# A graph network's first pass: six of a panel's ten row-tile pairs made on chip, four loaded (were five and five)

### What is the reference?

```
x:   (5120, 64) f32        adj: (5120, 5120) f32

e   = concat(pu0*pu1 * (diag_u*x_u @ W_u) + x_u,          # 2048 user rows
             pi0*pi1 * (diag_i*x_i @ W_i) + x_i)          # 3072 item rows
h   = adj @ (adj.T @ e)
L0  = (h - mean) * rsqrt(var + 1e-5) * ln_gamma + ln_beta + x
x1  = layernorm(x + L0)

hid = tanh(concat([x1, t], axis=1) @ W1 + b1)
XB  = x1 @ B.T
L1  = hid @ W2 + b2 + adj @ XB - sum(adj, axis=1, keepdims=True) * XB
out = layernorm(x1 + L1)
```

### Which lines change?

One more pair of each panel is made and one less loaded; the order in which TensorE takes them, the host's copy of the loaded rows and the places of the piece loads follow.

```diff
-MADE = [(0, 0), (0, 2), (2, 0), (2, 2), (4, 0)]
+MADE = [(0, 0), (0, 2), (2, 0), (2, 2), (4, 0), (4, 2)]
 LOADED = [(c, t) for c in range(CHUNKS) for t in (0, 2) if (c, t) not in MADE]
 MADES = len(MADE)
 LOADS = len(LOADED)
@@
-TAKEN = [("loaded", 0), ("made", 0), ("loaded", 1), ("made", 1), ("loaded", 2),
-         ("made", 2), ("loaded", 3), ("made", 3), ("loaded", 4), ("made", 4)]
+TAKEN = [("loaded", 0), ("made", 0), ("made", 1), ("loaded", 1), ("made", 2),
+         ("made", 3), ("loaded", 2), ("made", 4), ("loaded", 3), ("made", 5)]
 SECOND_AFTER = [0, 1, 1, 1, 1, 1, 1, 1, 1, 2]
@@
                     for m in range(LOADS):
                         load_rows(k, u, m)
-                        for c in ahead[m:m + 1]:
+                        for c in ahead[m:m + 1] if m < LOADS - 1 else ahead[m:]:
                             load_piece(k + (u + 1) // SLOTS, (u + 1) % SLOTS, c)
```

### What did one profiled run look like?

How to read it: one execution, slowest core, us unless ns; L and a number is a source line. 1 busy time by engine, 2 the same in 40 slices (tenths; PEclk the granted TensorE clock), 3 DMA queues, 4 the chain that set the end, 5 groups by cost and what they waited for, 6 DMA issues and landing times.

```text
span 638.3 us, 11064 instructions
## 1 busy us (share of the span) xinstructions
PE 593.0 (93%) x3485; PEld 258.6 (41%) x3485; DVE 346.6 (54%) x829; ACT 285.0 (45%) x699; POOL 275.7 (43%) x648
## 2 busy tenths in 40 slices
PE   5469999999999999999999999999999999999974
PEld 5234444444444444444444445334432233333321
DVE  3867898667777766867766875376720000000026
ACT  2656766766667666666666666211112300000012
POOL 0557897665666666666666666000000000003304
PEclk9789999999999999999999999999999999999998
DMA  8999999999999999999999992089999799999992
GB/s 314 422 415 416 417 417 415 418 417 416 415 417 419 417 419 417 416 418 416 417 419 417 418 408 79 1 337 423 421 420 421 289 412 420 421 424 420 421 423 94
DMA packets 41649, 244.59 MB, mean 383 GB/s; under 512 B 4624, under 2 KB 5008, under 8 KB 18448
## 3 DMA queue, kind: packets, MB, share of 16 engines
q1 hardware_dynamic: 41616, 244.20, 93.3%
HBM read 242.87 MB, written 1.31 MB: 383 GB/s over the span
## 4 chain that ended last, share of the span: by engine, by line
DMA 48%; PE 44%; SPq 4%; ACT 1%; DVE 1%; issue 1%; DVEq 0%
DMA scratch<-in_adj_rows 43%; PE acc L775 20%; PE acc L715 9%; PE bank_a L686 5%; DMA ring<-in_adj 4%; PE bank_v L686 4%; SPq L298 3%; PE acc L828 2%; PE bank_y L660 1%; PE bank_v L653 1%; PE bank_y L817 1%; PE bank_v L817 1%; ACT e_ht L514 1%; ACT e_ht L495 0%; PE bank_a L653 0%
## 5 line engine op out<-in xcount | busy, mean ns | idle before, releaser
L379 POOL COPY scratch<-scratch 32x256 f32<-32x256 f32 x600 | 239.6, 399 | 142.6 <-PE bank_v L686 52.2
L439 ACT COPY scratch<-scratch 32x256 f32<-32x256 f32 x600 | 241.4, 402 | 77.7 <-PE bank_v L686 32.4
L715 PE MATMUL acc<-ring,y_sb 128*64 128x512 f32 x800 | 201.7, 593 | 0.4 <-ACT y_sb L452 0.4
L775 PE MATMUL acc<-ring,scratch 128*64 128x512 f32 x800 | 177.3, 594 | 4.0 <-DMA ring<-in_adj 3.4
L563 DVE STREAM_TRANSPOSE scratch<-ring 128x1024 f32<-128x1024 f32 x100 | 124.4, 1245 | 89.4 <-ACT scratch L439 54.0
L571 DVE COPY scratch<-scratch 32x256 f32<-32x256 f32 x400 | 165.4, 413 | 6.0 <-PE bank_a L686 1.2
L686 PE MATMUL bank_v<-scratch,e_ht 128*64 128x256 f32 x800 | 106.1, 389 | 13.4 <-DMA scratch<-in_adj_rows 11.6
L686 PE MATMUL bank_a<-scratch,e_ht 128*64 128x256 f32 x800 | 106.2, 387 | 5.7 <-DMA scratch<-in_adj_rows 4.0
L775 PEld LDWEIGHTS acc<-ring,scratch 128*64 128x64 f32 x800 | 58.1, 137 | 114.8 <-issue 106.4
L686 PEld LDWEIGHTS bank_v<-scratch,e_ht 128*64 128x64 f32 x800 | 54.5, 138 | 86.6 <-DMA scratch<-in_adj_rows 41.2
L686 PEld LDWEIGHTS bank_a<-scratch,e_ht 128*64 128x64 f32 x800 | 54.2, 137 | 80.9 <-DMA scratch<-in_adj_rows 36.4
(11 more groups left out here) (71 smaller groups left out, 184.5 us busy)
## 6 DMA issues: line engine op xcount, KB each, us to landing
ring<-in_adj SPq DMA_DIRECT2D x180, 1024.0 KB, 15.6
scratch<-in_adj_rows SPq DMA_DIRECT2D x100, 512.0 KB, 13.7
xrow<-in_x SPq DMA_DIRECT2D x1, 1280.0 KB, 5.5
out_rows<-xrow SPq DMA_DIRECT2D x5, 256.0 KB, 2.0
columns_sb<-in_columns SPq DMA_DIRECT2D x1, 181.5 KB, 5.4
matrices_sb<-in_matrices SPq DMA_DIRECT2D x1, 128.0 KB, 5.4
lines_sb<-in_lines SPq DMA_DIRECT2D x1, 66.5 KB, 7.2
```

The lines of the kernel that those rows point to most:

```text
L379: last = nc.gpsimd.tensor_copy(quadrant_column(made_pair(n), r, q), quadrant_column(blocks_of(n), q, r))
L439: last = nc.scalar.copy(quadrant_column(made_pair(n), r, q), quadrant_column(blocks_of(n), q, r))
L715: last = pe.matmul(acc[h * D:(h + 1) * D, c, :], y_sb[:, f * D:(f + 1) * D], piece(u, c, f, h), start=False, stop=False, skip_group_check= ...
L775: last = pe.matmul(acc[h * D:(h + 1) * D, c, :], weights[:, f * D:(f + 1) * D], piece(u, c, f, h), start=(first and f == 0), stop=False, s ...
```

### How fast was the old version?

| | us |
|---|---|
| time, median of 3 runs | 641.29 (640.23 to 641.81) |
| the profiled execution's own time | 640.1 |
| span of its profile | 638.3 |
| TensorE matmuls busy | 593.0 (93%) |
| VectorE busy | 346.6 (54%) |
| ScalarE busy | 285.0 (45%) |
| GpSimd busy | 275.7 (43%) |
| bytes moved | 244.59 MB, 383 GB/s |

### Did it help?

Slower: a run takes 0.64% more time than it did.

| | before | after |
|---|---|---|
| time, median, us | 641.31 (640.23 to 641.81) | 644.84 (644.48 to 645.18) |
| ratio, 95% interval | | 1.0064 (1.0052 to 1.0076) |
| span of the profile, us | 638.3 | 642.7 |
| bytes moved, MB | 244.59 | 234.13 |
| VectorE / ScalarE / GpSimd busy, us | 346.6 / 285.0 / 275.7 | 400.3 / 333.5 / 322.4 |

What follows compares the result with a forecast made beforehand. TensorE with a short wait, no longer the transfers, was to bound pass 1: 2 us over nineteen panels plus 1 to 2 us from the first panel, 641.3 - 3.5 = 637.8 us, range 631 to 643 us.

Steps and rivals of the forecast that it cites:

- Transfers stop setting the pace: Pass 1: dropping one 512 KB load per panel cuts transfers from 18.8 to 17.6 us, so another engine sets the pace.
- The new wait for the fourth made pair: Each pass 1 panel: TensorE waits some 0.45 us for the fourth made pair, making the period about 18.7 us.
- The pair's own path: After the y copy: ScalarE's copies to 3.2 us, two transpose-and-copy rounds of 5.8 us, fourth made pair ready at 9.1 us.
- TensorE's own panel: Pass 1: ten positions at 1.77 us, with y sum and double second product, make about 18.3 us without waits.
- The gain per steady panel: Pass 1 panels after the first: period 0.1 us shorter, 2 us over nineteen panels.
- The first panel gives 1 to 2 us: First panel of pass 1: no longer held by a fifth load, it gains 1 to 2 us.
- The way to the other side: Copying engines slow one another or ScalarE is late: wait 0.8 us, period 19.1, kernel about 645 us; chance of slower 0.19.

### Why was the prediction wrong?

The prediction was 637.8 us, faster than before; the kernel took 644.84 us, slower.

**What made it slower: GpSimd's ten additions, left out of the sum.** GpSimd adds x to itself and then beta, in ten operations of 1.04 and 1.27 us, behind ten made pairs in a row, in the third and fourth panels of pass 1. The prediction listed what TensorE, VectorE and ScalarE do in a panel and treated all panels alike; it had no term for GpSimd. With an addition behind it, a made pair costs GpSimd 3.74 to 3.98 us. With five made pairs a panel that was 38.6 us in the two panels together, which last 37.7 us, and it stayed hidden; with six it is 43.8 us, and the two panels took 20.91 and 22.78 us instead of 18.84 and 18.82. That is 6.0 us. With the additions spread over ten panels and nothing else altered, the changed kernel took 637.95 us beside 640.23 us before: 2.3 us faster instead of 3.5 us slower, and both panels were back at 18.74 us. Spread in the same way in the kernel before, they changed nothing (640.42 us beside 640.23 us). The page of before had it in view: GpSimd stood at 8 and 9 tenths in the slices from 64 to 96 us, and mostly at 6 in the steady state.

Within those two panels the additions also hold VectorE up: its four copies take 2.2 to 2.5 us with an addition of x + x and 2.72 us with one of beta, against 1.80 us in the fullest ordinary stretch, and end only 0.1 to 0.2 us behind the addition. TensorE's waits there ended with these copies: for the product at 88.75 us GpSimd had placed its share by 87.20, VectorE by 88.70. Neither engine had a pause from pair to pair. GpSimd's own copies and addition fill the 3.98 us, while VectorE would need 3.05 us with copies of 1.80 us; that GpSimd's time alone would hold the pace is worked out from this and was not tried. The Trainium skill, "SBUF — State Buffer", section "SBUF: two separate sides", says that GpSimd and VectorE share a pair of ports: a GpSimd operation, or a VectorE operation in a mode with two ports (which an f32 copy from SBUF to SBUF is, by the same section), keeps the pair for its whole length if it starts first, while the other waits. The late end of the copies agrees with that, with 2.72 against 1.80 us, but no run here took the additions and the port apart.

**Transfers stop setting the pace: right.** The forecast was that 7.34 MB a panel instead of 7.86 MB would free TensorE from the loads. A loaded pair landed 6.7 us after its issue (13.7 before), and the 49.4 us that TensorE's weight loads had waited for loaded pairs between 100 and 340 us were gone.

**The new wait for the fourth made pair: right in place, too small.** It was put at 0.45 us a panel behind the y copy, ScalarE's copies and two rounds of VectorE; the trace shows 0.71 us. The pair's own path was sized well: ready 9.1 us into the panel by forecast, 9.15 us in the trace (237.23 to 246.38). What was off is TensorE's way there. Where pairs are ready, one first product follows the next after 1.72 us; the forecast took 1.77 us for every place, from a gap behind a product of 1.08 us, and products of that length stand behind a wait or a y sum. TensorE's own panel was so put at 18.3 us and is 18.0, and by as much as it comes sooner it waits longer. Thus the period did not depend on the slip: 18.7 us was forecast, 18.72 us measured. That the order and not any engine's total work sets this period was shown by taking the fourth made pair one place later, behind a loaded one: the panel fell to 17.96 us and the kernel, with additions spread, to 626.9 us, 11 us below the run with additions spread alone.

**The gain per steady panel: small as forecast.** 0.1 us was forecast, 0.2 us came (18.96 to 18.74 us in the mean of fifteen panels), since some panels of the kernel before took 19.0 to 19.5 us.

**The first panel gives 1 to 2 us: wrong.** It was expected to be held by its fifth load. The first y copy came 0.15 us sooner. In the first panel TensorE now waited for made pairs (four waits of 0.8 to 1.7 us) where it had waited for loads, and it began the second panel 0.93 us sooner. Most of that went to the clock: the first product there took 1.98 us instead of 1.19, at a granted clock of 0.50 against 0.71 from 42.40 to 44.50 us. What a steady clock would have left there was not tried.

**The way to the other side** was forecast as a wait of 0.8 us in all panels, 645 us in sum. The time was nearly that, by luck and not by that way: the steady panels stayed at 18.7 us and two panels held the loss.

### What carries over to other kernels?

When work moves from a transfer to engines, go through every engine that takes a share, and through the stretches in which it has something else to do: a side job that was hidden by a slower resource comes to the surface when that resource is relieved. A side job whose result is needed late should be spread over many rounds, not put into rounds in a row. Behind a chain that starts anew each round (here the y copy), place the products made on chip where their deadlines leave room for the whole chain; taking one of them a place later was worth 11 us here, with the additions spread, where the sixth made pair by itself had given 2.3 us.

### What did the runs show of the hardware?

Four VectorE copies of 32x256 f32 took 1.38 us in a stretch where GpSimd was at rest in part, 1.54 to 1.80 us with GpSimd copying beside them all along, and 2.2 to 2.7 us with a GpSimd addition of 128x512 among them. The additions themselves took 1.04 us (x + x) and about 1.27 us (beta) in all these places. TensorE's granted clock was 1.00, its level of 2.4 GHz, from the third to the last panel of pass 1, so it has no part in the 6.0 us; in the second panel it was 0.95 in the kernel before and 0.92 after, and that panel took 19.32 and 19.63 us.
